# One core, eight fused layers: who writes the second high copy of the queries and the f16 probabilities of the narrow attentions

**Trace summary.** One profiled execution on the slowest core, in us unless ns is written; L12 is line 12 of the kernel. 1 busy time (PEld: TensorE's weight loads), 2 busy tenths in 40 slices (PEclk: granted clock), 3 DMA queues, 4 the chain that ended last, 5 costly groups with the idle time before them and its releaser, 6 DMA issues.

```text
span 2125.6 us, 39912 instructions
## 1 busy us (share of the span) xinstructions
PE 1965.8 (92%) x13904; PEld 1135.0 (53%) x13904; DVE 1581.5 (74%) x4071; ACT 1357.1 (64%) x3945; POOL 204.7 (10%) x209
## 2 busy tenths in 40 slices
PE   4888999999999999999975888999899999999778
PEld 2554444466666666666633555444555555555444
DVE  6777555787777777777767767767898899898763
ACT  3875211387777777777753774434788888888621
POOL 3872000000000000000000553000000000000020
PEclk9999999999999999999998998999999999999999
DMA  6330112144445444543440330211133333333200
GB/s 226 71 56 31 52 38 70 50 87 98 92 83 110 95 83 93 102 93 73 93 99 16 75 66 26 80 50 50 48 69 93 89 74 91 73 83 84 60 6 40
DMA packets 318935, 157.65 MB, mean 74 GB/s; under 512 B 309648, under 2 KB 309648, under 8 KB 311312
## 3 DMA queue, kind: packets, MB, share of 16 engines
q1 hardware_dynamic: 318736, 155.09, 30.9%
HBM read 77.44 MB, written 2.10 MB: 37 GB/s over the span
## 4 chain that ended last, share of the span: by engine, by line
PE 57%; DVE 25%; ACT 9%; issue 5%; POOL 2%; DMA 1%; SPq 0%; ACTq 0%; DVEq 0%; POOLq 0%
PE bank L729 54%; ACT hid L1676 4%; DVE masked L2225 3%; DVE hid L2266 3%; DVE negmax L2229 2%; DVE wa_lo L1792 2%; DVE x L2238 2%; DVE oT_lo L2256 2%; DVE negmax_n L1966 1%; DVE wo_lo L1792 1%; ACT bd_hi L1553 1%; PE bank L824 1%; ACT k L1572 1%; DVE xnT_lo L1859 1%; DVE stats L1815 1%
## 5 line engine op out<-in xcount | busy, mean ns | idle before, releaser
L729 PE MATMUL bank<-xnT_hi,wa_hi 128*128 128x512 f16 x736 | 278.8, 379 | 4.6 <-PE bank L729 1.8
L729 PE MATMUL bank<-xnT_hi,wa_lo 128*128 128x512 f16 x736 | 278.8, 379 | 0.0
L729 PE MATMUL bank<-xnT_lo,wa_hi 128*128 128x512 f16 x736 | 278.8, 379 | 0.0
L729 PE MATMUL bank<-wo_hi,oT_hi 128*128 128x512 f16 x576 | 221.6, 385 | 29.4 <-DVE oT_lo L2256 28.1
L2266 DVE SCALAR_TENSOR_TENSOR hid<-probs,inv_total,hid 128x256 f16<-128x256 f32 (+1 forms) x512 | 179.9, 413 | 81.8 <-ACT hid L1676 81.8
L729 PE MATMUL bank<-wo_lo,oT_hi 128*128 128x512 f16 x576 | 221.8, 385 | 0.0
L729 PE MATMUL bank<-wo_hi,oT_lo 128*128 128x512 f16 x576 | 221.7, 385 | 0.0
L729 PE MATMUL bank<-wa_hi,xnT_hi 128*128 128x512 f16 (+3 forms) x640 | 202.1, 321 | 5.5 <-DVE hid L1928 2.6
L729 PE MATMUL bank<-wa_lo,xnT_hi 128*128 128x512 f16 (+3 forms) x640 | 202.1, 321 | 0.0
L729 PE MATMUL bank<-wa_hi,xnT_lo 128*128 128x512 f16 (+3 forms) x640 | 202.1, 321 | 0.0
L1635 ACT ACTIVATE probs<-bank,negmax,rms_r 128x256 f32<-128x256 f32 x256 | 141.0, 561 | 95.1 <-DVE negmax L2222 95.1
(11 more groups left out here) (259 smaller groups left out, 4793.6 us busy)
## 6 DMA issues: line engine op xcount, KB each, us to landing
raw<-in_w_qkv_dram SPq DMA_DIRECT2D x18, 1536.0 KB, 6.7
raw<-in_w_out_dram SPq DMA_DIRECT2D x18, 1024.0 KB, 5.3
raw<-in_w_ffn_dram SPq DMA_DIRECT2D x15, 1024.0 KB, 4.8
pT<-hid SPq DMA_TRANSPOSE x256, 3.1
raw<-in_w_ffn0d_dram SPq DMA_DIRECT2D x7, 512.0 KB, 3.5
x<-in_x_dram SPq DMA_DIRECT2D x4, 512.0 KB, 5.5
expert_b<-in_expert_b_dram SPq DMA_DIRECT2D x1, 2048.0 KB, 9.3
kT<-k SPq DMA_TRANSPOSE x128, 2.4
```

What stands on the lines that cost most here:

```text
L729: mm = pe.matmul(dst, l, r, start=start and k == 0, stop=stop and k == n - 1)
```

**Timings so far.**

| what | value |
|---|---|
| time, median of 3 runs | 2126.37 us (2125.09 to 2128.09) |
| span of the profiled execution | 2125.6 us |
| PE busy | 1965.8 us (92%) |
| DVE busy | 1581.5 us (74%) |
| ACT busy | 1357.1 us (64%) |
| POOL busy | 204.7 us (10%) |
| chain that ended last | PE 57%, DVE 25%, ACT 9%, issue 5%, POOL 2%, DMA 1% |

**Task.**

```python
def _L2_xattn_ref(query, key, value, Wq, Wk, Wv, Wo):      # L0 is this plus rope on q and k
    q = (query @ Wq).reshape(b, sq, 32, 16).transpose(0, 2, 1, 3)
    k = (key @ Wk).reshape(b, sk, 8, 16).transpose(0, 2, 1, 3)
    v = (value @ Wv).reshape(b, sk, 8, 16).transpose(0, 2, 1, 3)
    k = jnp.repeat(k, 4, axis=1)
    v = jnp.repeat(v, 4, axis=1)
    scores = jnp.einsum('bhqd,bhkd->bhqk', q, k) * HEAD_DIM ** (-0.5)
    probs = jax.nn.softmax(scores, axis=-1)
    out = jnp.einsum('bhqk,bhkd->bhqd', probs, v)
    return out.transpose(0, 2, 1, 3).reshape(b, sq, 512) @ Wo

x = x + _L0_xattn_ref(_layernorm(x), ctx_4096, ctx_4096, itok_BxS2_0_2047, ...)
...
x = x + _L2_xattn_ref(_layernorm(x), ctx_4096, ctx_4096, ...)
```

**Modification.** The second high copy of the queries (slot 2) is no longer written by ScalarE but copied by VectorE from slot 0 (`q_dup`), and the transpose waits for it too. For some units ScalarE makes only the float32 exponential, and the float16 one is cast from it: in attention 0 by VectorE for unit 0 of every batch; in attention 2 by VectorE for units 0 and 5 and by GpSimd for units 2 and 7. `casts_before` counts the casts for the semaphores.

```diff
--- before.py
+++ after.py
@@ -118,6 +118,17 @@
 OUT_PROJ_AT = {6: (0,), 7: (1, 2, 3)}
 
 
+CAST_DVE = ((0,), (0, 5))
+CAST_POOL = ((), (2, 7))
+
+
+def casts_before(groups, n, j):
+
+    at = [len(groups[m]) for m in range(2)]
+    b, g = divmod(j, G)
+    return sum(at[:n]) * B + b * at[n] + sum(k < g for k in groups[n])
+
+
 def scores_at(f, g):
 
     return (SCORES_AT if f else FIRST_SCORES_AT).get(g, ())
@@ -497,6 +508,7 @@
         nb_max_rows_act, k_zero = sem("nb_max_rows_act"), sem("k_zero")
         n_consts, nb_qn, nb_kn, nb_qparts, nb_kparts, ng_plo = (
             sem(n) for n in ("n_consts", "nb_qn", "nb_kn", "nb_qparts", "nb_kparts", "ng_plo"))
+        nb_qdup, ng_cast, ng_cast_pool = sem("nb_qdup"), sem("ng_cast"), sem("ng_cast_pool")
         angles, sines = sem("angles"), sem("sines")
 
         f0_gu, f0_y, f0_silu, f0_hid, f0_split, down_scaled, f0_add = (
@@ -555,6 +567,7 @@
                 if b >= 3:
                     sp.wait_ge(ng_turned, (BB - 2) * G)
                 sp.wait_ge(nb_qparts if n == 0 else nb_qlo, b + 1)
+                sp.wait_ge(nb_qdup, n * B + b + 1)
                 sp.dma_start_transpose(qst(b).rearrange("p (r t) -> p r t", t=S), q_parts[:, :]).then_inc(nb_qturned, 16)
                 sp.wait_ge(nb_kparts if n == 0 else nb_klo, b + 1)
                 sp.dma_start_transpose(k_home[b % 3].rearrange("p (r t) -> p r t", t=S), k_parts[:, :]).then_inc(nb_kturned, 16)
@@ -671,6 +684,11 @@
                 if j >= 4:
                     pool.wait_ge(ng_attn, J - 3)
                 p32, hi, lo = p_ring(j)
+                if j % G in CAST_DVE[n]:
+                    pool.wait_ge(ng_cast, casts_before(CAST_DVE, n, j) + 1)
+                elif j % G in CAST_POOL[n]:
+                    pool.tensor_copy(hi, p32).then_inc(ng_cast_pool, 1)
+                    pool.wait_ge(ng_cast_pool, casts_before(CAST_POOL, n, j) + 1)
                 pool.tensor_tensor(lo, p32, hi, ALU.subtract).then_inc(ng_plo, 1)
 
             def narrow(n, rope):
@@ -1412,10 +1430,8 @@
                     else:
                         act.wait_ge(nb_projq, BB + 1)
                         src, scale = bank[Q][:, :], 0.25 * UNSCALE
-                    for slot in (0, 2):
-                        op = act.activation(q_part_slots[:, slot], src.rearrange("p (m c d) -> p m c d", m=2, d=ND), ACT.Copy,
-                                            scale=scale)
-                    op.then_inc(nb_qhi, 1)
+                    act.activation(q_part_slots[:, 0], src.rearrange("p (m c d) -> p m c d", m=2, d=ND), ACT.Copy,
+                                   scale=scale).then_inc(nb_qhi, 1)
 
                 def k_part(b):
                     BB = n * B + b
@@ -1469,8 +1485,10 @@
                         act.wait_ge(ng_plo, J - 3)
                         act.wait_ge(ng_attn, J - 3)
                     p32, hi, lo = p_ring(j)
-                    act.activation(p32, bank[PT0 + j % 2][:, :], ACT.Exp)
-                    act.activation(hi, bank[PT0 + j % 2][:, :], ACT.Exp).then_inc(ng_exp, 1)
+                    op = act.activation(p32, bank[PT0 + j % 2][:, :], ACT.Exp)
+                    if j % G not in CAST_DVE[n] + CAST_POOL[n]:
+                        op = act.activation(hi, bank[PT0 + j % 2][:, :], ACT.Exp)
+                    op.then_inc(ng_exp, 1)
 
                 def out_hi(b):
                     act.wait_ge(nb_oT, n * B + b + 1)
@@ -1929,6 +1947,20 @@
                                                           0.25 * UNSCALE, q_part_slots[:, 0, m], ALU.mult, ALU.subtract)
                         op.then_inc(nb_qlo, 1)
 
+                def q_dup(b):
+
+                    dve.wait_ge(nb_qhi, n * B + b + 1)
+                    dve.tensor_copy(q_part_slots[:, 2], q_part_slots[:, 0]).then_inc(nb_qdup, 1)
+
+                def cast(j):
+
+                    J = n * UNITS + j
+                    dve.wait_ge(ng_exp, J + 1)
+                    if j >= 4:
+                        dve.wait_ge(ng_attn, J - 3)
+                    p32, hi, lo = p_ring(j)
+                    dve.tensor_copy(hi, p32).then_inc(ng_cast, 1)
+
                 def products(s3, a3, b3, cs, sn, h, done):
                     dve.tensor_tensor(a3, s3, cs.broadcast_to([P, h, ND]), ALU.mult)
                     dve.tensor_tensor(b3[:, :, 0:8], s3[:, :, 8:16], sn[:, :, 0:8].broadcast_to([P, h, 8]), ALU.mult)
@@ -2001,6 +2033,7 @@
                 q_part(0)
                 if rope:
                     k_rope(0)
+                q_dup(0)
                 kv_low(0)
                 for j in range(-G, UNITS + 5):
                     b, g = divmod(j, G)
@@ -2011,6 +2044,7 @@
                         normalise(b - 1, 1)
                     if not rope and g == 3 and p < B:
                         q_part(p)
+                        q_dup(p)
                     if f < B:
                         for e in scores_at(f, g):
                             row_max(f, e)
@@ -2018,10 +2052,14 @@
                         q_part(p)
                     if g == (4 if b < B else 3) and b >= 1:
                         out_lo(b - 1)
+                    if rope and g == 5 and p < B:
+                        q_dup(p)
                     if rope and g == 6 and p < B:
                         k_rope(p)
                     if g == 7 and 0 <= b < B:
                         normalise(b, 0)
+                    if 0 <= j < UNITS and g in CAST_DVE[n]:
+                        cast(j)
                     if g == 6 and f < B:
                         spread_max(f)
                     if g == 6 and p < B:
```

**Predicted.** The prediction took TensorE to bound both narrow attentions. From 2126.4 us it subtracted 5 us for waits on late exponentials and added 2 us for six query copies, giving 2123.4 us, range 2115 to 2131 us.

**Effect.** Run time went up by 0.54%.

The change made the kernel slower: 2139.05 us in the median of 4 runs (2138.98 to 2139.6) against 2127.23 us of the kernel before, a ratio of 1.0054 (95% interval 1.0041 to 1.0067). Single executions of every variant spread by several microseconds, so differences under about 2 us aren't read here.

A forecast was written before the change was run, and what follows sets the result against it.

The forecast's parts named there:

- the sum: Whole kernel: 2126.4 us before, minus 5 us won, plus 2 us for query copies, gives 2123.4 us.
- TensorE bounds the narrow attentions: Attentions 0 and 2: ScalarE itself waits for TensorE's turned scores, 14.1 us in 120 us of attention 2.
- Earlier exponentials: Attentions 0 and 2: less ScalarE work saves 5 us, half of about 10 us lost through late exponentials and GpSimd.
- Six query copies ahead of the row maxima: Attention 2: VectorE's copies, at about 0.35 us each, delay row maxima TensorE waits for, costing 2 us.
- so it has room: Attention 2: GpSimd waited 21.2 us for half of the units, so it can take two casts per batch.
- the bounds of 0.54 and 1.16 us: Upper limits for one added operation: 0.54 us for VectorE's copy or cast, 1.16 us for GpSimd's cast.
- The way to a slower kernel: Attention 2: VectorE's casts wait for exponentials, delaying row maxima; about 2133 us. Slower by over 0.2% had chance 0.19.

The follow-up runs named there:

- second profile: The changed kernel itself, nothing altered, measured again beside the experiments: median 2138.39 us of 5; the profiled execution was the fastest, 2133.38 us.

**Why the prediction was wrong.**

The prediction was 2123.4 us, with a range of 2115 to 2131 us, for a change that takes two ScalarE operations per batch off attention 0 and five off attention 2. Measured were 2139.05 us against 2127.23 us, slower by 0.5%.

**The main cause** is an interaction in attention 2 of three moves that the sum priced one by one (5 us won, 2 us lost; the runs gave nothing won and 11 us lost): VectorE's copy of the queries, VectorE's casts of two units and GpSimd's casts of two. Together they cost 11.2 us (2138.39 against 2127.20 us with attention 2 left alone); with any one of them taken back the cost is at most 2.8 us. The place of the copy is the hinge: with all the work kept, and the copy only moved behind the row maxima for which TensorE waits, the kernel took 2129.17 us. In the table "attention 2" is the stretch from its first exponential to its last addition to x in the profiled execution; it is free of what varies elsewhere between executions.

| attention 2 (attention 0 changed in all) | us | ratio to before | attention 2, us |
|---|---|---|---|
| nothing changed | 2127.20 | 0.9996 | 137.7 |
| query copy on VectorE alone | 2126.34 | 0.9997 | 137.8 |
| copy and VectorE's casts | 2126.77 | 1.0005 | 138.9 |
| copy and GpSimd's casts | 2129.96 | 1.0006 | 140.2 |
| both kinds of casts, no copy | 2127.16 | 0.9997 | 138.5 |
| all three | 2138.39 | 1.0054 | 147.7 and 144.9 |
| all three, VectorE's casts at the head of their step | 2131.68 | 1.0010 | 142.0 |
| all three, copy moved behind the row maxima | 2129.17 | 1.0014 | 139.3 |

Before the change attention 2 took 138.6 us.

How the three interact is shown for the batches at full clock: the casts, late on VectorE and added on GpSimd, put a subtraction of GpSimd where the copy stands, the copy then takes 1.00 us in place of 0.28, the row maxima come later, and the batch is 15.5 us long in place of 14.9.

Point by point:

- *TensorE bounds the narrow attentions, ScalarE has slack behind it: right.* With two to five operations less per batch ScalarE waited longer for TensorE (32.2 us in 128 us of attention 2, 14.1 us in 120 us before), and the kernel wasn't faster.
- *Earlier exponentials would win back half of the 10 us that TensorE waits for GpSimd, 5 us: wrong.* With all casts in place and the copies on ScalarE the time was 2127.16 us, with attention 2 untouched 2127.20 us. Taking the second exponential away doesn't bring the low part earlier, since the cast must be done in its stead; for the units cast by VectorE it came later, and TensorE's wait for GpSimd in attention 2 went up from 3.9 to 9.8 us.
- *Six query copies ahead of the row maxima at about 0.35 us, 2 us: the term that was mis-sized.* I took one duration. Measured in attention 2 were 0.28 us with GpSimd idle and up to 1.00 us with a GpSimd subtraction running, a mean of 0.74 us over six, 4.4 us in all. Alone, with 0.28 us in most batches, the copy cost nothing measurable (2126.34 us), less than the 2 us; with both kinds of casts beside it, it decided over some 9 to 11 us. So what was wrong is that the costs of the copy and of the casts were added up as if each kept its size beside the others.
- *GpSimd waited 21.2 us for half of its units, so it has room: wrong as an argument.* It has idle time in sum, but what counts is when it works. The casts themselves took 0.41 us on VectorE and 0.62 us on GpSimd, well within the bounds of 0.54 and 1.16 us, but they filled the gap into which the copy would have fallen. With GpSimd's casts undone the copy's median was 0.33 us (0.79 us with them), and the time 2126.77 us.
- *The way to a slower kernel, casts that wait for the exponential and hold up the row maxima, 2133 us: the right operations, another wait.* VectorE's casts hardly ever waited (0.1 us idle before all 24); VectorE came to them too late, 2.3 us after the exponential of unit 0 was over, and GpSimd waited 31.9 us for them. With the same casts moved to the head of their step the kernel took 2131.68 us.

What isn't settled is where all of the 9 us lie. From one turning of the row maxima on TensorE (once per batch) to the next, the seven periods of attention 2 are, in us:

| | 1 | 2 | 3 | 4 | 5 | 6 | 7 | from the last turning to the end |
|---|---|---|---|---|---|---|---|---|
| before | 15.0 | 14.8 | 14.9 | 20.0 | 14.9 | 15.2 | 15.1 | 31.1 |
| changed | 17.4 | 14.7 | 15.5 | 20.6 | 16.1 | 15.8 | 16.1 | 34.1 |
| changed, second profile | 17.4 | 14.7 | 15.5 | 20.5 | 16.4 | 15.8 | 15.3 | 32.5 |

A copy of 1.00 us stands in periods 3 and 6 of both changed profiles, and these are 0.6 us longer. Period 5 is as long with a copy of 0.28 us (second profile) as with one of 1.00 us. Period 1 is as long (17.4 us) in the kernel with VectorE's casts undone, whose attention 2 takes 140.2 us. So the stretched copies directly make only a small part of the 9 us, and even all six copies with their full length, 4.4 us, are less than half of it. That the copy's place decides over the loss is shown; the way from it to the rest of the 9 us is not.

TensorE's clock is part of the picture. The two windows rows show it (us, busy us of PE, PEld, DVE, ACT, POOL, then the mean granted clock), before:

```profile
1178.00:1328.00 150.00, 128.87 (x1453) 80.66 (x1454) 106.97 (x246) 103.45 (x223) 76.97 (x71) 0.93 0.25 56
```

and after:

```profile
1178.00:1328.00 150.00, 123.12 (x1389) 76.94 (x1386) 108.27 (x227) 86.10 (x184) 85.42 (x87) 0.90 0.24 56
```

The window holds 11 us of what follows attention 2 before the change; over the attention alone the means are 0.93 and 0.90 again. A mean of 0.90 in place of 0.93 is more time at 1.2 rather than 2.4 GHz. But with VectorE's casts undone the mean was 0.90 too, and attention 2 took 140.2 us: the lower clock alone doesn't cost the 9 us. No run separates its share from the waits themselves.

**What to carry to other kernels.**

Moving work from an engine that isn't the bound to others wins only if what is waited for comes earlier; ask when the receiving engine reaches the new operation in its own order, and what stands behind it there. An idle sum on an engine isn't room: look at whether the new operations fall into the same moment as one that holds them up. When several small moves are made together, undo them one at a time and also try one alone, since here three single undoings each gave back most of the loss and none of the parts was its owner.

**What the runs showed of the hardware.**

A float16 copy of 128x512 by VectorE, SBUF to SBUF, took 0.28 us with GpSimd idle and up to 1.20 us when it began while a GpSimd operation was running; it then ended about 0.15 us after that operation (1219.53 against 1219.38 us). In these cases it was VectorE that waited. Where the copy began first, at 37.90 us, it took 0.29 us, and the GpSimd operation that began 0.04 us later took 1.26 us, while the median of its kind is 1.16 us. The copy isn't the only one: behind a running GpSimd operation VectorE's low part of a weight piece took up to 1.66 us in place of 0.68, and one of its normalisations up to 1.50 us in place of 0.54, in the kernel before just as well (1.62 and 1.51 us). A cast from float32 of the same size took 0.41 us, in stretches where GpSimd had nothing running. The Trainium skill, "VectorE: DVE Perf Modes", section "Mode 4×_2P — both tricks at once", states that a one-source operation on 16-bit data in SBUF can use both ports and handle four elements per cycle; the 0.28 us against 0.41 us for the cast and 0.68 us for an addition from PSUM agree in order.
